# A fused Mamba, attention and MLP kernel: side work in the scan later, convolution biases on ScalarE, attention in two sets of four banks

## The chip, the cores and the metric

The kernel runs on one core of a Trainium2 chip. The metric is the device time of one execution in microseconds (us). One launch computes the whole reference for both batch entries.

## The reference, cut

The input is 2 sequences of 1024 rows of 128 features. All arithmetic of the kernel is fp32 but for some small operands of matmuls in bf16.

```python
def _L0_attn_ref(x, ...):
    # mamba_block
    xz = rmsnorm(x, norm_m_w) @ in_proj_w.T            # 128 -> 512
    x_ssm, z = jnp.split(xz, 2, axis=-1)
    x_ssm = silu(causal depthwise conv of 4 taps(x_ssm) + conv_b)
    ssm_p = x_ssm @ x_proj_w.T                         # B (16), C (16), dt (1)
    delta = softplus(dt_raw @ dt_w.T + dt_b); A = -exp(A_log)
    # for each t: h = exp(delta*A)*h + delta*B*x ; y = sum over 16 states of h*C
    y = selective_scan(x_ssm, delta, A, Bp, Cp, D_skip) # + x * D_skip
    h = x + (y * silu(z)) @ out_proj_w.T
    # attention_block: 4 heads of 32, 2 key/value heads, causal softmax, then SwiGLU of 341
    ...
x = _layernorm(x + _L0_attn_ref(x, ...), axis=-1)
x = _layernorm(x + _L0_ffn_ref(x, ...), axis=-1)       # 128 -> 512, gelu, -> 128
```

## The kernel before

Features lie on the partitions, time on the free axis. A loop runs over the two batch entries; in it the 1024 time steps are two chunks c of CT = 512, so a full tile is 128x512 and fills one of the eight PSUM banks. The order of every engine is written out by hand, and engines meet through counting semaphores (the dictionary S). An engine never passes an instruction that waits.

**Mamba.** In-projection and convolution are four accumulating matmuls per half of the 256 channels (`conv`, line 992); u counts the halves of both chunks. Half 1 of chunk 0 is convolved on VectorE instead. The bias of the convolution enters as a matmul with one row (`conv_bias`, line 984) ahead of the four. ScalarE takes a tanh of the bank (`tanh_x`), VectorE multiplies (`gate_x`, line 683) to get SiLU.

**The scan** handles 32 pairs k: state n = k mod 16 of chunk k // 16, both channel halves. For each pair TensorE spreads a row of B and one of C over the partitions (line 1022, `spread_b` and `row`); ScalarE exponentiates the decays (line 490) and stores the rows of C (line 450) and, for the ten pairs in POOL_PAIRS, of B (line 458); VectorE multiplies the drive (line 756) unless the pair is in POOL_PAIRS, where GpSimd does it (line 342), and runs two scans (line 803); GpSimd multiplies states by C (line 356, `hc_sb`); TensorE sums these products over the states into the two banks of `Y_BANK` (`sums(k - 2)`, line 1063). `skip(c)` (line 1052) opens these banks with x * D_skip. Rows use one bank, so each row matmul waits for ScalarE's store of the row before. Side work stands at chosen k: delta of chunk 1, gates of z, and of chunk 0 `finish_y` (line 762, y * silu(z)), `out_proj`, `add_mamba` (line 767), the norm, q and k.

**Attention.** Scores are computed twice. First near-diagonal units w = 0 to 11 (`scores`, line 1164; 128 queries by up to 512 keys, four heads in four banks), each reduced to row maxima by VectorE (`head_max`, line 842). Then the transposed scores (`scores_t(g)`, line 1199, g = 0 to 3 for chunk 0 and 4 to 11 for chunk 1) with the maxima subtracted through a small matmul (line 1203), exponentiated on ScalarE (line 563), and multiplied with the values and with ones (`weighted`, line 1221). `max_rows` turns the maxima into rows. `inverse_sum` and `weighted_values` (line 877) finish a chunk. After it come output projection, SwiGLU, layer norm, MLP and layer norm.

## Time and profile before

| | us |
|---|---|
| three runs | 557.92, 561.93, 563.78 |
| median | 561.93 |
| profiled execution | 564.43 |
| its span, first to last instruction | 562.6 |
| TensorE matmul busy | 450.0 (80%) |
| VectorE busy | 379.3 (67%) |
| ScalarE busy | 293.3 (52%) |
| GpSimd busy | 226.7 (40%) |

Times below count from the start of the span. The two batch entries follow each other: VectorE's instruction ahead of the scan (line 742) starts at 33.44 us in the first and at 306.71 us in the second, so one entry takes 273.3 us. In the first entry the scan runs to 162.7 us, the attention to about 243 us, and SwiGLU, layer norms and MLP to about 287 us. The second goes through the same at the same distances. PEclk in the page is TensorE's granted clock as a share of 2.4 GHz.

### The profile page before, as it was taken

How to read it: one execution, taken by the hardware profiler on the slowest of the kernel's cores; microseconds unless marked ns; L12 is line 12 of the kernel's file. 1: busy time of each engine (PE TensorE's matmuls, PEld its weight loads, DVE VectorE, ACT ScalarE, POOL GpSimd, SP SyncE). 2: the span in 40 equal slices, each digit the busy share in tenths (PEclk: the TensorE clock that was granted, in tenths of full speed). 3: DMA queues.
4: the chain of work that ended last, by engine and by line, in shares of the span. 5: the costliest groups of instructions: out<-in, count | busy, mean ns of one | idle time of the engine just before them, and what ended most of it. 6: DMA issues, size and time to landing. Idle time of an engine off the chain costs nothing. (4 is left out here: it accounts for less than half of the span.)

```text
span 562.6 us, 6400 instructions
## 1 busy us (share of the span) xinstructions
PE 450.0 (80%) x1788; PEld 185.5 (33%) x1788; DVE 379.3 (67%) x407; ACT 293.3 (52%) x519; POOL 226.7 (40%) x119
## 2 busy tenths in 40 slices
PE   3859878597887689989986897767788866998885
PEld 1314232232333233333632333222333333323335
DVE  3487999969966713754257799987799565166514
ACT  4345976645722035764816478674574101566482
POOL 3416899986940000000000579998698000000010
PEclk9777989988999768999979598998999977889999
DMA  6000000000000000001010000000000000000011
GB/s 231 0 0 1 1 1 0 1 1 0 1 2 0 1 0 1 2 1 37 2 42 0 1 2 0 0 1 1 0 0 1 1 1 0 1 1 2 0 37 39
DMA packets 1768, 5.82 MB, mean 10 GB/s; under 512 B 320, under 2 KB 320, under 8 KB 1600
## 3 DMA queue, kind: packets, MB, share of 16 engines
q1 hardware_dynamic: 1728, 5.34, 2.7%
q8 instruction: 18, 0.29, 0.2%
q14 instruction: 22, 0.18, 0.1%
HBM read 4.29 MB, written 1.05 MB: 9 GB/s over the span
## 5 line engine op out<-in xcount | busy, mean ns | idle before, releaser
L356 POOL TENSOR_TENSOR hc_sb<-state_sb,crow_sb 128x1024 f32<-128x1024 f32 x62 | 146.1, 2367 | 95.3 <-DVE state_sb L803 84.3
L1063 PE MATMUL ps<-hc_sb,c_sb 128*128 128x512 f32 x256 | 127.2, 622 | 5.6 <-POOL hc_sb L356 5.3
L490 ACT ACTIVATE ps<-delta_sb,nega_sb 128x512 f32<-128x512 f32 x128 | 85.9, 690 | 48.7 <-DVE state_sb L803 41.3
L361 POOL TENSOR_TENSOR delta_sb<-delta_sb,b_sb 128x512 f32<-128x512 f32 x4 | 4.1, 1037 | 211.5 <-DVE delta_sb L937 211.5
L1022 PE MATMUL ps<-bc_sb,selbc_sb 96*128 96x512 bf16 x128 | 47.7, 408 | 49.1 <-DVE drive_sb L756 19.0
L563 ACT ACTIVATE state_sb<-ps 128x512 f32<-128x512 f32 (+3 forms) x96 | 39.3, 497 | 57.5 <-PE ps L1209 50.5
L1063 PEld LDWEIGHTS ps<-hc_sb,c_sb 128*128 128x128 f32 x256 | 48.5, 197 | 50.3 <-issue 37.8
L756 DVE TENSOR_TENSOR drive_sb<-du_sb,ps 128x1024 f32<-128x1024 f32 x44 | 53.6, 1218 | 9.8 <-PE ps L1022 6.9
L803 DVE TENSOR_TENSOR_SCAN state_sb<-ps,drive_sb 128x512 f32<-128x512 f32 x48 | 55.5, 1205 | 3.2 <-ACT ps L490 3.2
L803 DVE TENSOR_TENSOR_SCAN state_sb<-ps,carry_sb,drive_sb 128x512 f32<-128x512 f32 x40 | 48.7, 1264 | 0.0
L1022 PEld LDWEIGHTS ps<-bc_sb,selbc_sb 96*128 96x128 bf16 x128 | 12.6, 99 | 105.6 <-ACT crow_sb L450 38.2
L342 POOL TENSOR_TENSOR pooldrive_sb<-du_sb,brow_sb 128x1024 f32<-128x1024 f32 x20 | 47.1, 2355 | 0.0
L450 ACT ACTIVATE crow_sb<-ps 128x512 f32<-128x512 f32 x62 | 36.1, 583 | 7.6 <-PE ps L1022 7.6
L1199 PE MATMUL ps<-l_sb,delta_sb 32*128 32x512 f32 (+3 forms) x192 | 33.1, 607 | 7.5 <-DVE negmax_sb L842 5.8
L1164 PE MATMUL ps<-delta_sb,l_sb 32*128 32x512 f32 (+3 forms) x192 | 25.6, 635 | 10.2 <-DVE farmax_sb L842 3.6
L992 PE MATMUL ps<-xn_sb,wconv_sb 128*128 128x512 f32 x48 | 33.3, 859 | 0.0
L920 DVE TENSOR_TENSOR hc_sb<-hc_sb,state_sb 128x2048 f32<-128x2048 f32 (+3 forms) x14 | 25.7, 1834 | 11.2 <-ACT state_sb L563 11.0
L803 DVE TENSOR_TENSOR_SCAN state_sb<-ps,carry_sb,pooldrive_sb 128x512 f32<-128x512 f32 x24 | 29.4, 1268 | 0.9 <-ACT ps L490 0.9
L458 ACT ACTIVATE brow_sb<-ps 128x512 f32<-128x512 f32 x20 | 11.9, 597 | 33.7 <-PE ps L1022 33.7
L877 DVE TENSOR_TENSOR l_sb<-rstd_sb,ps 128x512 f32<-128x512 f32 x4 | 2.7, 687 | 39.1 <-ACT rstd_sb L573 39.1
L842 DVE TENSOR_REDUCE negmax_sb<-ps 128x4 f32<-128x512 f32 (+3 forms) x16 | 23.8, 1485 | 3.8 <-PE ps L1168 3.7
L968 PE MATMUL ps<-sq_sb,c_sb 128*128 128x512 f32 x36 | 20.1, 657 | 6.6 <-DMA c_sb<-cst 6.6
(166 smaller groups left out, 660.9 us busy)
## 6 DMA issues: line engine op xcount, KB each, us to landing
x_sb<-x SPq DMA_DIRECT2D x3, 512.0 KB, 3.5
w_sb<-wts SPq DMA_DIRECT2D x1, 1365.0 KB, 9.4
out<-out_sb SPq DMA_DIRECT2D x4, 256.0 KB, 2.1
state_sb<-convw SPq DMA_DIRECT2D x1, 640.0 KB, 7.1
c_sb<-cst SPq DMA_DIRECT2D x1, 337.0 KB, 5.4
w_sb<-wts SPq DMA_DIRECT2D x1, 314.0 KB, 5.7
b_sb<-b SPq DMA_DIRECT2D x1, 0.5 KB, 6.8
```

The lines of the kernel that those rows point to most:

```text
L342: nc.gpsimd.tensor_tensor(pooldrive_sb[:, slot:slot + 2, :], du_sb[:, p // NSTATE, :, :], twice(brow_sb[:, m % NBROW, :]), ALU.mult).then_ ...
L356: nc.gpsimd.tensor_tensor(hc_sb[:, slot:slot + 2, :], state_sb[:, st:st + 2, :], twice(crow_sb[:, k % NCROW, :]), ALU.mult).then_inc(S["hc ...
L450: nc.scalar.activation(crow_sb[:, k % NCROW, :], bank(ROW_BANK_S), ACT.Copy).then_inc(S["row_stored"], 1)
L490: nc.scalar.activation(decay(2 * k + h), delta_sb[:, c, h, :], ACT.Exp, scale=nega_sb[:, NSTATE * h + n:NSTATE * h + n + 1]).then_inc(S["d ...
L563: nc.scalar.activation(pt_sb[:, v // 4 % 2, h, q0:CT], bank(st_bank(v), q0, CT), ACT.Exp).then_inc(S["probs_ready"], 1)
L756: nc.vector.tensor_tensor(drive_sb[:, slot:slot + 2, :], du_sb[:, k // NSTATE, :, :], twice(bank(b_bank(j))), ALU.mult).then_inc(S["drive_ ...
L803: nc.vector.tensor_tensor_scan(state_sb[:, i % NST, :], decay(i), d, first, ALU.mult, ALU.add).then_inc(S["state_ready"], 1)
L920: nc.vector.tensor_tensor(probsum_sb[:, :, q0:CT], probsum_sb[:, :, q0:CT], probs, ALU.add).then_inc(S["probsum_ready"], 1)
L992: last = mm(bank(IN_BANK[u]), wconv_sb[:, j, 128 * half:128 * half + 128], xn_sb[:, c * CT + j:c * CT + j + CT], start=False, stop=(j == D ...
L1022: return mm(to, selbc_sb[0:96, n, :], bc_sb[0:96, c, :], start=True, stop=True)
L1063: mm(bank(Y_BANK + h), C("ident"), hc_sb[:, (2 * k + h) % NHC, :], start=False, stop=(k % NSTATE == NSTATE - 1)).then_inc(S["hc_summed"], 1)
L1199: mm(bank(st_bank(v), q0, CT), k_sb[rows, j * 128:(j + 1) * 128], q_sb[rows, at], start=True, stop=False)
```

## The change

It consists of five parts.

1. The one-row bias matmuls go. `tanh_x` adds half the bias inside its tanh, and a second ScalarE instruction (Identity, in place in the PSUM bank) adds the bias before `gate_x` reads the bank. Of these there are three per batch entry, for u = 0, 2 and 3.
2. `skip` no longer opens the banks of y. The first `sums` of each chunk does; `skip(0)` is issued at k = 7 instead of 1, `skip(1)` at k = 26 instead of behind pair 18's row.
3. Side work for chunk 1 stands one pair later on most engines. `finish_y(0, h)` now follows the scan of pair 18 for the same h. `out_proj(0)` stands one pair earlier on TensorE (k = 20), `add_mamba(0)` one later on VectorE (k = 22), the first norm two later (k = 27).
4. The first unit of scores is issued ahead of `out_proj(1)`, and its maxima ahead of `add_mamba(1)`.
5. Units of maxima and chunk 0's transposed scores take turns in banks 0 to 3 and 4 to 7. All exponentials of chunk 0 come before its products with the values: four slots hold them (`probs`), where there were two. The products with the values for chunk 0 use banks 2 and 3.

```diff
-        ROW_BANK = [0, 5]
-        V_BANK = 2
-        MEANSQ = [4, 5, 3, 2, 7, 7, 6, 7, 1, 0]
+        ROW_BANK = [5, 1]
+        PV_BANK, DEN_BANK = [2, 6], [3, 7]
+        UNIT_BANK = [0, 0, 0, 0, 0, 4, 4, 0, 0, 4, 4, 4]
+
+        def probs(g):
+
+            return crow_sb if g == 2 else pooldrive_sb if g == 3 else pt_sb[:, g % 2, :, :]
+
+        V_BANK = 4
...
                     act.wait_ge(S["inproj_ready"], count("inproj_ready", u + 1))
-                    nc.scalar.activation(thx_sb[:, u // 2, u % 2, :], bank(IN_BANK[u]), ACT.Tanh,
-                                         scale=0.5).then_inc(S["tanh_ready"], 1)
+                    h = u % 2
+                    nc.scalar.activation(thx_sb[:, u // 2, h, :], bank(IN_BANK[u]), ACT.Tanh, scale=0.5,
+                                         bias=cbh_sb[:, h:h + 1])
+                    nc.scalar.activation(bank(IN_BANK[u]), bank(IN_BANK[u]), ACT.Identity,
+                                         bias=W("cb", h, h + 1)).then_inc(S["tanh_ready"], 1)
 
...
-                    if k == 12:
+                    if k == 13:
                         tanh_z(5)
-                    if k == 14:
+                    if k == 15:
                         tanh_z(6)
...
-                        act.wait_ge(S["pv_ready"], count("pv_ready", v // 4 - 1))
+                    if c == 1:
+                        act.wait_ge(S["pv_ready"], count("pv_ready", v // 4 - 3 if v < 24 else v // 4 - 1))
                     if v >= 24:
                         act.wait_ge(S["probsum_ready"], count("probsum_ready", v // 4 - 5))
-                    nc.scalar.activation(pt_sb[:, v // 4 % 2, h, q0:CT], bank(st_bank(v), q0, CT),
+                    nc.scalar.activation(probs(v // 4)[:, h, q0:CT], bank(st_bank(v), q0, CT),
                                          ACT.Exp).then_inc(S["probs_ready"], 1)
...
                 for v in range(16):
                     exponential(v)
-                    if v == 3:
-                        store_max_rows(1)
+                store_max_rows(1)
                 inverse_sum(0)
...
-                    if k in (1, 2):
-                        gate_x(k + 1)
-                    if k == 6:
+                        if k == 18:
+                            finish_y(0, h)
...
                         bc_parts(1)
-                    if k in (10, 12, 14, 16):
-                        gate_z(4 + (k - 10) // 2)
-                    if k == 18:
-                        finish_y(0, 0)
-                        finish_y(0, 1)
-                    if k == 21:
+                    if k in (11, 13, 15, 17):
+                        gate_z(4 + (k - 11) // 2)
+                    if k == 22:
...
                 finish_y(1, 1)
+                head_max(0)
                 add_mamba(1)
-                head_max(0)
                 head_max(1)
+                head_max(2)
                 attention_norm(1)
-                head_max(2)
+                head_max(3)
                 store_k1()
-                head_max(3)
...
-                def conv_bias(u):
-
+                def conv(u):
+
+                    c, half = u // 2, u % 2
+                    pe.wait_ge(S["xn_ready"], count("xn_ready", c + 1))
                     if u == 0:
                         pe.wait_ge(S["log_ready"], count("log_ready", 2))
-                    if u >= 2:
+                    else:
                         pe.wait_ge(S["gated_ready"], count("gated_ready", 2))
-                    mm(bank(IN_BANK[u]), cbrow_sb[:, 128 * (u % 2):128 * (u % 2) + 128], onerow_sb[:, :], start=True,
-                       stop=False)
-
-                def conv(u):
-
-                    c, half = u // 2, u % 2
-                    pe.wait_ge(S["xn_ready"], count("xn_ready", c + 1))
                     for j in range(DCONV):
                         last = mm(bank(IN_BANK[u]), wconv_sb[:, j, 128 * half:128 * half + 128],
-                                  xn_sb[:, c * CT + j:c * CT + j + CT], start=False, stop=(j == DCONV - 1))
+                                  xn_sb[:, c * CT + j:c * CT + j + CT], start=(j == 0), stop=(j == DCONV - 1))
                     last.then_inc(S["inproj_ready"], 1)
...
 
                 def skip(c):
-
-                    if c == 0:
+                    for h in range(NH):
+                        mm(bank(Y_BANK + h), wdsk_sb[:, h, :], xs_sb[:, c, h, :], start=False, stop=False)
+
+                def sums(k):
+
+                    if k < NPAIR - 1:
+                        pe.wait_ge(S["hc_ready"], count("hc_ready", k + 1))
+                    if k == 0:
                         pe.wait_ge(S["bcrest_ready"], count("bcrest_ready", 1))
                         pe.wait_ge(S["dtpre_ready"], count("dtpre_ready", 2))
                     for h in range(NH):
-                        if c == 1:
+                        if k == NSTATE:
                             pe.wait_ge(S["y_ready"], count("y_ready", h + 1))
-                        mm(bank(Y_BANK + h), wdsk_sb[:, h, :], xs_sb[:, c, h, :], start=True, stop=False)
-
-                def sums(k):
-
-                    if k == NSTATE:
-                        skip(1)
-                    if k < NPAIR - 1:
-                        pe.wait_ge(S["hc_ready"], count("hc_ready", k + 1))
-                    for h in range(NH):
                         if k == NPAIR - 1:
                             pe.wait_ge(S["lasthc_ready"], count("lasthc_ready", h + 1))
...
                         conv(3)
-                    if k == 1:
-                        skip(0)
                     if k >= 2:
                         sums(k - 2)
-                    if k == 3:
+                    if k in (7, 26):
+                        skip(k // NSTATE)
+                    if k == 4:
                         x_proj_dt(1)
...
+                    if k == 20:
                         out_proj(0)
                     if k == 24:
                         meansq(count, 2)
...
-                    i, k0, k1, k = near_unit(w)
+                    i, k0, k1 = near_unit(w)
+                    k = UNIT_BANK[w]
                     if w == 0:
                         pe.wait_ge(S["q_stored"], count("q_stored", 1))
                         pe.wait_ge(S["k_stored"], count("k_stored", 1))
-                        pe.wait_ge(S["y_ready"], count("y_ready", 4))
-                    elif w < 4:
-                        pe.wait_ge(S["headmax_ready"], count("headmax_ready", w))
+                        pe.wait_ge(S["drive_ready"], count("drive_ready", vector_pairs(NPAIR)))
+                        pe.wait_ge(S["lasthc_ready"], count("lasthc_ready", 2))
                     elif w == 4:
                         pe.wait_ge(S["q_stored"], count("q_stored", 2))
                         pe.wait_ge(S["k_stored"], count("k_stored", 2))
+                        pe.wait_ge(S["headmax_ready"], count("headmax_ready", 4))
+                    elif w == 5:
                         pe.wait_ge(S["v_stored"], count("v_stored", 1))
+                        pe.wait_ge(S["maxrow_stored"], count("maxrow_stored", 1))
+                    elif w == 7:
+                        pe.wait_ge(S["probs_ready"], count("probs_ready", 4))
+                    elif w == 9:
+                        pe.wait_ge(S["probs_ready"], count("probs_ready", 8))
                     else:
-                        pe.wait_ge(S["headmax_ready"], count("headmax_ready", w - 1))
-                    if w == 6:
-                        pe.wait_ge(S["maxrow_stored"], count("maxrow_stored", 1))
...
                     at = slice(c * CT + q0, (c + 1) * CT)
+                    if g < 3:
+                        pe.wait_ge(S["headmax_ready"], count("headmax_ready", 2 * g + 5))
                     if g == 0:
-                        pe.wait_ge(S["headmax_ready"], count("headmax_ready", 12))
+                        pe.wait_ge(S["maxrow_stored"], count("maxrow_stored", 1))
+                    if g == 3:
+                        pe.wait_ge(S["probs_ready"], count("probs_ready", 12))
                     if g == 4:
                         pe.wait_ge(S["maxrow_stored"], count("maxrow_stored", 2))
-                        pe.wait_ge(S["probs_ready"], count("probs_ready", 16))
+                        pe.wait_ge(S["headmax_ready"], count("headmax_ready", 12))
+                    if g == 5:
+                        pe.wait_ge(S["attn_stored"], count("attn_stored", 1))
                     for h in range(HEADS):
                         v = 4 * g + h
-                        if 5 <= v < 16:
-                            pe.wait_ge(S["probs_ready"], count("probs_ready", v - 4))
-                        elif v >= 22:
+                        if v >= 22:
                             pe.wait_ge(S["probs_ready"], count("probs_ready", v - 5))
...
                        stop=True).then_inc(S["centered_ready"], 1)
 
-                for w in range(2):
-                    scores(w)
+                scores(0)
+                out_proj(1)
+                scores(1)
                 meansq(count, 3)
                 scores(2)
+                scores(3)
                 q_proj(1)
                 k_proj(1)
-                scores(3)
                 values()
                 scores(4)
+                max_rows(0)
                 scores(5)
-                max_rows(0)
-                for w in range(6, 12):
-                    scores(w)
                 scores_t(0)
+                scores(6)
+                scores(7)
+                scores_t(1)
+                scores(8)
+                scores(9)
+                scores_t(2)
+                scores(10)
+                scores_t(3)
+                scores(11)
+                weighted(0)
+                weighted(1)
+                weighted(2)
                 max_rows(1)
-                scores_t(1)
-                weighted(0)
-                scores_t(2)
-                weighted(1)
-                scores_t(3)
-                weighted(2)
+                weighted(3)
...
 
 def st_bank(v):
 
-    return v % 5 if v < 16 else (v - 16) % 6
+    return (0, 4, 0, 0)[v // 4] + v % 4 if v < 16 else (4, 5, 0, 1, 2, 3)[(v - 16) % 6]
 
```

**TensorE, around pair 18.** Before: the last row of C for pair 19, then `skip(1)` (line 1052) with its waits for `finish_y`, the sums of pair 16, and pair 21's row of B.

```order
L1022 MATMUL ps<-bc_sb,selbc_sb 128x512 [waits bcparts_ready,row_stored]
L1051 ISA
L1052 MATMUL ps<-xs_sb,wdsk_sb 128x512 [waits y_ready]
L1051 REGISTER_ALU
L1052 MATMUL ps<-xs_sb,wdsk_sb 128x512 [waits y_ready]
L1059 REGISTER_ALU
L1063 MATMUL ps<-hc_sb,c_sb 128x512 [waits hc_ready]
L1063 MATMUL ps<-hc_sb,c_sb 128x512
L1030 REGISTER_ALU
L1022 MATMUL ps<-bc_sb,selbc_sb 128x512 [waits drive_ready]
```

After: line 1021 is the spread, line 1059 the sums.

```order
L1021 MATMUL ps<-bc_sb,selbc_sb 128x512 [waits bcparts_ready,row_stored]
L1050 REGISTER_ALU
L1056 ISA [waits hc_ready]
L1059 MATMUL ps<-hc_sb,c_sb 128x512 [waits y_ready]
L1056 REGISTER_ALU
L1059 MATMUL ps<-hc_sb,c_sb 128x512 [waits y_ready]
L1029 REGISTER_ALU
L1021 MATMUL ps<-bc_sb,selbc_sb 128x512 [waits drive_ready]
```

The waits for y stand at the sums themselves, and the two matmuls of `skip` are gone from this place.

**VectorE, pair 18.** Before: the two scans (line 803), both products for y (line 762), the next pair.

```order
L803 SCALAR_TENSOR_TENSOR state_sb<-ps,carry_sb,drive_sb 128x512 [waits carry_ready,decay_ready]
L793 REGISTER_ALU
L803 SCALAR_TENSOR_TENSOR state_sb<-ps,carry_sb,drive_sb 128x512 [waits carry_ready,decay_ready]
L762 TENSOR_TENSOR dt_sb<-zs_sb,ps 128x512 [waits hc_summed] x2
L789 REGISTER_ALU [waits drive_ready]
```

After: line 808 is the scan, line 767 the product.

```order
L808 SCALAR_TENSOR_TENSOR state_sb<-ps,carry_sb,drive_sb 128x512 [waits carry_ready,decay_ready]
L767 TENSOR_TENSOR dt_sb<-zs_sb,ps 128x512 [waits hc_summed]
L798 REGISTER_ALU
L808 SCALAR_TENSOR_TENSOR state_sb<-ps,carry_sb,drive_sb 128x512 [waits carry_ready,decay_ready]
L767 TENSOR_TENSOR dt_sb<-zs_sb,ps 128x512 [waits hc_summed]
L794 REGISTER_ALU [waits drive_ready]
```

Each product follows the scan of its own half.

**TensorE, attention.** Before: the last two units of maxima, and only then the first transposed scores (line 1199).

```order
L1164 MATMUL ps<-delta_sb,l_sb 128x512 [waits headmax_ready]
L1164 MATMUL ps<-delta_sb,l_sb 128x512 x3
L1158 REGISTER_ALU
L1164 MATMUL ps<-delta_sb,l_sb 128x512 [waits headmax_ready]
L1164 MATMUL ps<-delta_sb,l_sb 128x512 x3
L1168 MATMUL ps<-maskb,identb 128x128 x4
L1188 REGISTER_ALU
L1199 MATMUL ps<-l_sb,delta_sb 128x512 [waits headmax_ready]
L1199 MATMUL ps<-l_sb,delta_sb 128x512 x3
L1203 MATMUL ps<-mrow_sb,onesb 128x512 x4
L1209 MATMUL ps<-identb,maskb 128x128 x4
```

After: line 1161 is `scores`, line 1200 `scores_t`. This is transposed group 0 behind unit 5, then units 6 and 7.

```order
L1185 REGISTER_ALU
L1200 MATMUL ps<-l_sb,delta_sb 128x512 [waits maxrow_stored,headmax_ready]
L1200 MATMUL ps<-l_sb,delta_sb 128x512 x3
L1204 MATMUL ps<-mrow_sb,onesb 128x512 x4
L1210 MATMUL ps<-identb,maskb 128x128 x4
L1157 REGISTER_ALU
L1161 MATMUL ps<-delta_sb,l_sb 128x512 [waits headmax_ready]
L1161 MATMUL ps<-delta_sb,l_sb 128x512 x3
L1153 ISA
L1161 MATMUL ps<-delta_sb,l_sb 128x256 [waits probs_ready]
L1161 MATMUL ps<-delta_sb,l_sb 128x256 x3
L1165 MATMUL ps<-maskb,identb 128x128 x4
```

The group of transposed scores now waits for the maxima of unit 4 alone (banks 0 to 3), and unit 7 waits for ScalarE's first four exponentials.

## Rows read from the trace of the kernel before

**Rows 1.** Busy time by stretch, first batch: PE, PEld, DVE, ACT, POOL, clock.
```profile
71.70:116.20 44.50, 32.70 (x73) 12.79 (x74) 41.44 (x38) 29.04 (x54) 44.45 (x20) 0.92 0.00 1
116.20:162.70 46.50, 38.38 (x93) 14.69 (x92) 39.67 (x35) 26.55 (x44) 37.19 (x16) 0.96 0.00 0
162.70:216.40 53.70, 42.32 (x312) 18.55 (x310) 25.02 (x22) 11.12 (x26) 0.00 (x0) 0.84 0.00 1
```

**Rows 2.** What VectorE waited for, 42 to 163 us: total, times, longest.
```profile
DVE xs_sb L683 <- ACT l_sb L404: 3.0, 1, 3.0
DVE zs_sb L767 <- PE ps L1071: 2.8, 1, 2.8
DVE drive_sb L756 <- PE ps L1022: 2.7, 1, 2.7
DVE state_sb L803 <- ACT ps L490: 2.1, 5, 0.7
DVE zs_sb L690 <- ACT zs_sb L409: 1.7, 2, 0.9
DVE e_sb L824 <- ACT ps L378: 1.0, 1, 1.0
```

**Rows 3.** What GpSimd waited for from TensorE, 42 to 163 us.
```profile
POOL hc_sb L356 <- PE ps L1063: 3.2, 2, 1.8
```

**Rows 4.** Timeline (start us, us, engine, line): start of the first entry.
```profile
13.47 1.63 PE L984 MATMUL ps<-onerow_sb,cbrow_sb 1*128 1x512 f32 x2
...
21.68 0.60 ACT L404 ACTIVATE l_sb<-ps 128x512 f32<-128x512 f32 x1 [8.46 <-PE ps L992]
```

**Rows 5.** Timeline: the one-row matmul ahead of the fourth convolution.
```profile
40.24 2.07 PE L984 MATMUL ps<-onerow_sb,cbrow_sb 1*128 1x512 f32 x2
```

**Rows 6.** Timeline: line 708 before the scan and inside it.
```profile
31.53 0.74 DVE L708 SCALAR_TENSOR_TENSOR bc_sb<-bc_sb,c_sb,bcrest_sb 96x512 bf16<-96x512 bf16 x1
...
78.94 2.65 DVE L708 SCALAR_TENSOR_TENSOR bc_sb<-bc_sb,c_sb,bcrest_sb 96x512 bf16<-96x512 bf16 x1
```

**Rows 7.** Timeline: VectorE's scans of pair 18, and TensorE behind them.
```profile
109.29 2.45 DVE L803 TENSOR_TENSOR_SCAN state_sb<-ps,carry_sb,drive_sb 128x512 f32<-128x512 f32 x2
...
112.38 3.27 PE L1052 MATMUL ps<-xs_sb,wdsk_sb 128*128 128x512 f32 x4 [2.19 <-DVE dt_sb L762]
...
115.44 2.34 PE L1063 MATMUL ps<-hc_sb,c_sb 128*128 128x512 f32 x4
...
125.24 1.88 PE L1071 MATMUL ps<-dt_sb,wout_sb 128*128 128x512 f32 x4
```

**Rows 8.** Timeline: attention of the first entry, 180 to 218 us.
```profile
180.58 2.29 DVE L842 TENSOR_REDUCE farmax_sb<-ps 128x4 f32<-128x2048 f32 x1 [0.86 <-PE ps L1164]
...
196.37 2.28 DVE L842 TENSOR_REDUCE negmax_sb<-ps 128x4 f32<-128x2048 f32 x1
...
198.71 2.09 PE L1199 MATMUL ps<-l_sb,delta_sb 32*128 32x512 f32 x8 [2.92 <-DVE negmax_sb L842]
...
205.54 1.94 PE L1221 MATMUL ps<-state_sb,vt_sb 128*32 128x512 f32 x8
...
216.34 2.04 ACT L563 ACTIVATE state_sb<-ps 128x512 f32<-128x512 f32 x4
...
216.46 0.69 DVE L877 TENSOR_TENSOR l_sb<-rstd_sb,ps 128x512 f32<-128x512 f32 x1 [17.10 <-ACT rstd_sb L573]
```

**Rows 9.** Timeline: TensorE late in attention, granted clock 1.00.
```profile
228.37 1.14 PE L1199 MATMUL ps<-l_sb,delta_sb 32*128 32x512 f32 x8
...
229.33 0.40 PE L1203 MATMUL ps<-mrow_sb,onesb 2*128 2x512 bf16 x4
...
229.99 1.06 PE L1221 MATMUL ps<-state_sb,vt_sb 128*32 128x512 f32 x8
```

**Rows 10.** Busy time in two stretches of attention, clock third from last.
```profile
184.00:188.00 4.00, 3.04 (x20) 1.53 (x20) 2.20 (x1) 0.00 (x0) 0.00 (x0) 0.58 0.00 0
...
200.00:204.00 4.00, 4.00 (x26) 2.34 (x20) 0.00 (x0) 2.52 (x5) 0.00 (x0) 0.50 0.00 0
```

110 lines of the change are left out of this document (52 added, 58 removed).

## The prediction

> **What bounds the kernel now.** I first read the busy shares: no engine is busy throughout, so the bound has to be found stage by stage, and the two batch entries are alike. I then cut the first entry into stretches [rows 1]. From 71.7 to 116.2 us GpSimd is busy for 44.45 of 44.5 us: nothing else can be gained there. From 116.2 to 162.7 us it is busy for 37.19 of 46.5 us, and VectorE for 39.67: neither is full, so they wait for something. In the attention up to 216.4 us nobody is full; TensorE has 42.32 of 53.7 us at a mean clock of 0.84, VectorE 25.02 and ScalarE 11.12, so the phases run one after the other.
>
> The list of VectorE's waits inside the scan [rows 2] gives 13.3 us in six causes. GpSimd's waits for sums are 3.2 us [rows 3].
>
> **The change part by part**, per batch entry.
>
> *Start of the entry.* The bias matmul of 1.63 us stands ahead of the convolution that the first tanh waits 8.46 us for [rows 4]. Without it the convolution ends 1.6 us earlier. ScalarE adds an Identity pass, which no row shows; the nearest is a tanh of the same bank, 0.60 us [rows 4], and from below it costs no less than a fixed part, so I take 0.6. Behind the tanh stands the second tanh, which moves with it. Net gain 1.0 us (bounds 0.5 and 1.6).
>
> *Fourth convolution (k = 0).* Its bias matmul takes 2.07 us [rows 5]. Behind the convolution TensorE has the row of C that ScalarE needs before it can do tanh and the decays of pair 3; VectorE waits 3.0 us for that tanh [rows 2]. Now the row comes 2.07 us earlier, and `gate_x(3)` stands behind pair 3's scans, so pair 3 no longer waits for it. Against it stand the two Identity passes, 0.6 us each, of which the second lies in this path. `skip(0)`, two matmuls, leaves the place too. By this pair 3's scans end 2.3 us earlier; the moved gate of 0.7 us then takes some back. I take 2.0 us (1.0 to 3.0). The GpSimd-bound stretch starts that much earlier and passes it on whole.
>
> *One pair later on most side work.* This changes who waits: 1.7 us for tanh of z [rows 2] should vanish, since TensorE's matmul and ScalarE's tanh gain a pair of distance. The stretch is GpSimd-bound, so only VectorE gets ahead. At pair 7 ScalarE now has relu and a table load together; the work of VectorE between (a drive, two scans, round_u) covers them. I count 0.5 us (−1 to 1.7).
> The last step of B and C, line 708, moves from pair 10 to 11. It took 0.74 us ahead of the scan and 2.65 us inside it [rows 6]. The Trainium skill's page "SBUF — State Buffer" (Who interferes with whom) says that a VectorE instruction with two SBUF inputs shuts out, or is shut out by, a GpSimd instruction that reads SBUF. The trace agrees in kind: the slow one ran while GpSimd was full. By that rule the move could cost or give 1.9 us according to where GpSimd stands; that is up to 3.8 us over both entries, a total of 529.4 us were VectorE the bound there. I leave the term at zero since GpSimd is as full at pair 11 as at 10, and VectorE is not the bound there.
>
> *Pair 18.* Before, VectorE's product for y released TensorE at 112.38 us, which then did skip (3.27 us) and the sums of pair 16 to 117.78 us [rows 7]; only behind them came pair 21's row of B, for which VectorE waited 2.7 us [rows 2]. The order now lets half 0 go one scan (half of the 2.45 us for two [rows 7]) earlier and drops skip. Two sum pairs of matmuls at the speed of [rows 7] end at about 114.7 us, 3 us earlier. The wait of 2.7 us goes, GpSimd's wait of up to 1.8 us [rows 3] also.
>
> *Output projection of chunk 0.* It ran at 125.24 to 127.12 us [rows 7], and VectorE waited 2.8 us for it [rows 2]. Now TensorE has it one pair earlier and VectorE one later. I followed TensorE's queue: sums of 16 to 114.7, then pairs 19 and 20 with 1.7 us of sums each and rows between, projection 119.8 to 121.5, pair 23's row of B at about 121.9, while VectorE wants it at 121.4. So a new wait of 0.5 us, late next, takes the place of 2.8. The norm's wait of 1.0 us goes as well; `skip(1)` at pair 26, 1.9 us like the four records of the projection [rows 7], is covered by TensorE's slack there, and would cost its 1.9 us without. Sum of these two parts: 2.7 + 2.8 + 1.0 − 0.5 = 6.0 us (3 to 6.8).
>
> GpSimd could become the bound: it has 2.0 us of head start and 9.3 us of idle time [rows 1], so at most 11 us can go; my 8.5 leaves it just beneath. I take the scan at 2.0 + 0.5 + 6.0, less 0.5 for waits I did not find: **8.0 us**, between 3 and 10.
>
> *Attention, first part.* The first unit ahead of the projection brings ScalarE's log 1 us forward, but TensorE's fixed sequence behind it gives 0.4 us at unit 4, whose maxima would start at 180.1 instead of 180.58 us [rows 8].
>
> *Attention, the turn.* Before, eight reductions run to 198.65 us; then transposed group 0 at half clock, 2.09 us for its first eight records against 1.14 at full [rows 8, 9], products of 1.94 us at half clock, and the chunk's last value at 216.46 us; VectorE stood idle 17.10 us. ScalarE starts group 4's exponentials at 216.34 us. After: a transposed group costs 1.14 + 0.40 us, and a mask of as much as the second, less overlap, at full clock [rows 9], the narrower ones less, 5.7 us for the four. I laid them between the units with each wait of the order: group 0 at 182.5, unit 6's maxima 185.6 to 187.9, group 1 at 188.0, unit 8's 190.9 to 193.2, group 2 at 193.3, unit 10's 196.2 to 198.5, unit 11's 200.1 to 202.4. So the reductions end 3.8 us later. But exponentials are then done (the last at 197.8 us), and what is left is products and ones of groups 0 to 2 from 200.1 us, 4.3 us (2 x 1.06 for the widest [rows 9]), the rows of maxima 0.4, group 3's 0.6, then log and exp of the inverse sum, two ScalarE passes of 0.6 us like that of [rows 4]: group 4's exponentials at 206.8 us, 9.5 us earlier. With the 0.4 above contained, and the following groups at their old pace, the gain is 9.5 us at full clock.
>
> *The clock.* Half clock stood in two stretches, 0.58 and 0.50 [rows 10], behind sparse work. TensorE gaps of 1 to 1.5 us remain at the end of the new turn, so one dip is likely; all products at half clock would cost 3.8 us (1.94 against 1.06 us for eight [rows 8, 9]). Against that, the old dip at 217 to 222 us may go, some 1.8 us. I take **9.0 us**, 5 to 11.
> The Trainium skill's page "TensorE: Matmul & The Clock Gate" (Part 1) has the array throttled by default and released by activity. By it the denser order would keep the full clock: 9.5 us, and 524.6 us in all; were a gap enough to halve the products, 5.7 us and 532.2 us. The trace shows either level close to the other [rows 9, 10].
>
> *Setup.* VectorE copied the bias row once; that and a smaller load give 0.3 us, once.
>
> **Sum.** Per entry 1.0 + 8.0 + 9.0 = 18.0, twice 36.0, plus 0.3: 36.3 us. The profiled execution of 564.43 us would come to 528.1; the median of 561.93 us is 2.5 us beneath it, so I expect **525.6 us**.
>
> **The rivals.**
> A: *the scan's waits only move.* TensorE is at 38.38 of 46.5 us in the second stretch [rows 1], and one more late row of B per side step would hold VectorE as before. For it: the one-bank row chain is untouched. Against: the 3.27 us of skip really leave the place. Scan gain 3 us instead of 8: 535.6 us.
> B: *the turn costs what it gives.* Reductions wait for transposed groups, and ScalarE's exponentials hold units 7 and 9. If TensorE is at half clock from 182 us to the end of the products, its work there, about 18 us by the full-clock durations [rows 9] (five units at 1.1 to 1.5, four transposed groups 5.7, products 5), doubles, and gaps of some 10 us absorb part; 8 us of the 9 are lost: 561.9 − 36.3 + 16 = 541.6 us. Against: the stretch is denser than before.
> C: *every wait goes and the clock stays up*: 1.5 + 10 + 11 = 22.5 per entry, 516.6 us.
> D, slower: *half clock through all of attention.* Place: the turn and all eight groups of chunk 1 at 2.6 us each (1.14 + 0.40 + 1.06 [rows 9]) with the two matmuls between them, some 42 us at full clock; price up to 30 us per entry on the path, less what gaps take. It decides from the point where more than 18 us per entry is lost, that is, where over 18 us of such work beyond the gaps runs at 1.2 GHz. All of it would give 561.9 − 36.3 + 60 = 586 us; the deciding middle, about 567 us. For it: the clock did halve in 8 us at a time [rows 10]. Against: 1.00 late in attention.
> That the order does not take effect can be left out: the lists of instructions show the turn.
>
> **How the numbers follow.** Forecast 0.54 (own range 519 to 533), A 0.16, B 0.12, C 0.12, A and B together (551 us) 0.03, D 0.03. From 516 to 545 us leaves 0.06 plus some tails out. A measurement tells 1% (5.6 us) from no change. Faster by over 1%: all but D and a part of A with B: 0.94; within 1%: 0.03; slower 0.03.
>
> **What the profile after would show.** In 42 to 163 us VectorE's waits for line 1067's projection and for the row of B behind pair 18 under 1 us each, and total waits under 6 us. GpSimd over 90% busy up to the scan's end. The last sums about 8 us earlier from the scan's start. The wait of `weighted_values` for the inverse sum below 5 us instead of 17.10, and ScalarE's first exponential of attention before the last reduction. Group 4's exponentials 25 to 28 us behind unit 4's maxima instead of 35.8. It would be wrong if ScalarE's side work (Identity, relu with a table load) held decays, if pair 26's skip did, or if the granted clock fell during the turn.

## The result

The kernel after took 529.14 us (median of 4 runs, 527.07 to 530.08), the kernel before 560.97 us in the same comparison (557.92 to 563.78). The ratio is 0.942, with a 95% interval of 0.937 to 0.947: 31.8 us less, where I forecast 36.3. Faster by over 1%, and within the range of 516 to 545 us. The profiled execution took 529.21 us, its span 527.4 us, 35.2 us less than the span of the trace before.

The total hides that terms missed in opposite directions: the scan gave far less than forecast, the start and the turn more, and only because these nearly cancel did the time come this close. That part is luck. First the stretches of the first entry that answer to [rows 1]: GpSimd's full stretch, the rest of the scan, and the attention up to group 4's exponentials (columns: PE, PEld, DVE, ACT, POOL, granted clock).
```profile
70.50:117.40 46.90, 36.19 (x75) 13.08 (x76) 42.77 (x41) 30.19 (x55) 46.74 (x21) 0.87 0.00 1
117.40:158.60 41.20, 37.13 (x89) 15.61 (x88) 34.72 (x32) 22.79 (x38) 32.63 (x14) 0.94 0.00 0
158.60:199.60 41.00, 32.30 (x305) 14.50 (x303) 25.30 (x23) 11.28 (x25) 0.00 (x0) 1.00 0.00 1
```
The attention stretch shrank from 53.7 to 41.0 us, at a clock of 1.00 instead of 0.84. GpSimd's full stretch is 46.9 us long instead of 44.5, and behind it GpSimd is busy for 32.63 of 41.20 us, 79%.

What VectorE waited for in the scan, 38 to 158 us, the answer to [rows 2] (total, times, longest), and GpSimd's waits for TensorE, the answer to [rows 3]:
```profile
DVE state_sb L808 <- ACT ps L497: 5.6, 4, 3.2
DVE drive_sb L761 <- PE ps L1021: 4.7, 3, 3.6
DVE state_sb L808 <- POOL pooldrive_sb L346: 2.3, 1, 2.3
DVE drive_sb L761 <- DVE state_sb L808: 0.5, 1, 0.5
DVE zs_sb L695 <- ACT zs_sb L416: 0.3, 1, 0.3
```
```profile
POOL hc_sb L360 <- PE ps L1059: 2.0, 3, 1.2
```
The old waits for the gate, the projection, z and the norm are gone or small, but other waits, for ScalarE's decays and rows of B above all, took their place: 13.4 us stand here against 13.3 before. In the traces the stretches are, in us (start: when VectorE begins the first product of the scan, line 756 or 761; scan: from there to the first product for y of chunk 1; turn: from there to `weighted_values(0)`; first and second entry):

```
                     ratio to before      start    scan           turn
before               1                    34.8     129.4  129.3   52.3  52.3
after                0.942 (.937-.947)    30.2     128.5  128.3   40.7  40.7
e1_attention         0.958 (.955-.962)    35.9     129.2  128.7   42.3  42.3
e2_nobias            0.979 (.975-.983)    30.1     127.1  124.9   51.9  51.8
e3_scanorder         0.985 (.981-.990)    33.0     123.7  127.6   49.9  52.5
e4_dt_early          0.926 (.922-.930)    32.4     125.4  121.9   40.7  40.7
e5_warm18            0.919 (.915-.923)    30.1     121.6  121.6   40.7  40.7
e6_oproj_late        0.926 (.921-.930)    31.9     122.7  121.4   44.0  42.3
e7_delta8            0.922 (.917-.926)    30.7     121.4  119.3   40.7  40.7
e8_warm_start        0.933 (.927-.938)    32.1     120.8  125.1   40.7  40.7
e9_both              0.916 (.911-.921)    31.8     119.8  119.8   42.4  42.4
e10_warm_begin       0.913 (.908-.917)    31.7     119.1  119.5   40.7  40.7
e11_after_warm18     0.928 (.924-.933)    31.9     124.7  124.7   40.7  40.7
e12_warm4            0.926 (.921-.932)    30.0     123.0  122.1   40.7  40.7
```

So the turn gave 11.6 us per entry, the start of the first entry 4.6, and the scan, for which I forecast 8.0, gave 1.0. These make 29.7 of the 35.2 us between the two traces; the other 5.5 lie outside the columns, among them the start of the second entry. Each row of the table is one trace, so a difference in it holds only for that execution, while the ratios stand on all of them.

**The turn.** Unit 4's maxima, the first exponentials, the last reduction, and group 4's exponentials with the inverse sum's product, the answer to [rows 8]:
```profile
173.94 2.29 DVE L846 TENSOR_REDUCE farmax_sb<-ps 128x4 f32<-128x2048 f32 x1 [1.34 <-PE ps L1161]
...
177.85 2.07 ACT L569 ACTIVATE state_sb<-ps 128x512 f32<-128x512 f32 x4 [3.01 <-PE ps L1210]
...
193.09 2.29 DVE L846 TENSOR_REDUCE negmax_sb<-ps 128x4 f32<-128x2048 f32 x1 [1.56 <-PE ps L1165]
...
199.33 0.69 DVE L881 TENSOR_TENSOR l_sb<-rstd_sb,ps 128x512 f32<-128x512 f32 x1 [3.23 <-ACT rstd_sb L579]
...
199.60 2.07 ACT L569 ACTIVATE state_sb<-ps 128x512 f32<-128x512 f32 x4 [0.31 <-PE ps L1204]
```
The first exponentials start 15 us ahead of the last reduction, `weighted_values` waits 3.23 us instead of 17.10, and group 4's exponentials come 25.7 us behind unit 4's maxima.

**The start.** The first convolution, for [rows 4]; in the trace before the same eight records took 6.54 us, from 15.03 us on:
```profile
12.74 3.60 PE L991 MATMUL ps<-xn_sb,wconv_sb 128*128 128x512 f32 x8
```

**The scan.** Two new stalls. The first I call the stall at pair 5: VectorE waits, ahead of the scans of pair 6, for decays that stand on ScalarE behind pair 5's `absolute(1)`, which waits for chunk 1's dt from TensorE (line 1009):
```profile
49.17 0.61 PE L1021 MATMUL ps<-bc_sb,selbc_sb 96*128 96x512 bf16 x2 [1.46 <-DVE drive_sb L761]
...
50.69 3.27 PE L1059 MATMUL ps<-hc_sb,c_sb 128*128 128x512 f32 x4
...
53.76 2.23 PE L1009 MATMUL ps<-xs_sb,wdt_sb 128*128 128x512 f32 x4
...
56.02 1.45 ACT L433 ACTIVATE l_sb<-ps,w_sb 128x512 f32<-128x512 f32 x2 [3.33 <-PE ps L1009]
...
58.09 2.34 DVE L808 TENSOR_TENSOR_SCAN state_sb<-ps,drive_sb 128x512 f32<-128x512 f32 x2 [3.15 <-ACT ps L497]
```
TensorE had paused for 1.46 us; then four records of sums took 3.27 us and four of dt 2.23, where other places show 1.88: half clock. At TensorE's pairs 19 to 21 it is the same: sums at half clock, then the projection (at full clock again), and only behind them the row of B for pair 23, for which VectorE waits 3.63 us:
```profile
113.63 3.62 PE L1059 MATMUL ps<-hc_sb,c_sb 128*128 128x512 f32 x4
...
117.47 2.79 PE L1059 MATMUL ps<-hc_sb,c_sb 128*128 128x512 f32 x4
...
120.10 1.88 PE L1067 MATMUL ps<-dt_sb,wout_sb 128*128 128x512 f32 x4
...
121.82 0.60 PE L1021 MATMUL ps<-bc_sb,selbc_sb 96*128 96x512 bf16 x2
...
122.24 1.22 DVE L761 TENSOR_TENSOR drive_sb<-du_sb,ps 128x1024 f32<-128x1024 f32 x1 [3.63 <-PE ps L1021]
```

### The profile page after: what moved, and what is told of

The parts are those of the page before. It is cut to its first block and busy times, and to the rows that moved or that the text cites. A ratio compares the mean times of both kernels' runs of the same rounds, so it can differ in the third digit from the quotient of the medians.

```text
span 527.4 us, 6361 instructions
## 1 busy us (share of the span) xinstructions
PE 422.4 (80%) x1776; PEld 177.9 (34%) x1776; DVE 376.8 (71%) x407; ACT 298.9 (57%) x525; POOL 226.5 (43%) x118
## 5 line engine op out<-in xcount | busy, mean ns | idle before, releaser
L1059 PE MATMUL ps<-hc_sb,c_sb 128*128 128x512 f32 x256 | 137.0, 663 | 11.8 <-POOL hc_sb L360 8.8
L1059 PEld LDWEIGHTS ps<-hc_sb,c_sb 128*128 128x128 f32 x256 | 50.2, 205 | 62.2 <-issue 39.8
L761 DVE TENSOR_TENSOR drive_sb<-du_sb,ps 128x1024 f32<-128x1024 f32 x44 | 53.7, 1220 | 14.2 <-PE ps L1021 10.7
L569 ACT ACTIVATE state_sb<-ps 128x512 f32<-128x512 f32 (+3 forms) x80 | 35.6, 529 | 20.9 <-PE ps L1210 16.5
L1161 PE MATMUL ps<-delta_sb,l_sb 32*128 32x512 f32 (+3 forms) x192 | 22.3, 533 | 12.7 <-DVE negmax_sb L846 4.7
L924 DVE TENSOR_TENSOR hc_sb<-hc_sb,state_sb 128x2048 f32<-128x2048 f32 (+3 forms) x14 | 25.7, 1834 | 8.0 <-ACT state_sb L569 7.8
L1200 PE MATMUL ps<-l_sb,delta_sb 32*128 32x512 f32 (+3 forms) x192 | 26.0, 529 | 4.7 <-DVE farmax_sb L846 3.2
L846 DVE TENSOR_REDUCE farmax_sb<-ps 128x4 f32<-128x2048 f32 x8 | 18.3, 2292 | 12.7 <-PE ps L1161 12.7
L991 PE MATMUL ps<-xn_sb,wconv_sb 128*128 128x512 f32 x48 | 26.7, 708 | 0.0
```

What stands on the lines that cost most here:

```text
L569: nc.scalar.activation(probs(v // 4)[:, h, q0:CT], bank(st_bank(v), q0, CT), ACT.Exp).then_inc(S["probs_ready"], 1)
L761: nc.vector.tensor_tensor(drive_sb[:, slot:slot + 2, :], du_sb[:, k // NSTATE, :, :], twice(bank(b_bank(j))), ALU.mult).then_inc(S["drive_ ...
L846: nc.vector.tensor_reduce(to, banks(UNIT_BANK[w], HEADS)[:, :, 0:k1 - k0], AX.X, ALU.max, negate=True).then_inc(S["headmax_ready"], 1)
L991: last = mm(bank(IN_BANK[u]), wconv_sb[:, j, 128 * half:128 * half + 128], xn_sb[:, c * CT + j:c * CT + j + CT], start=(j == 0), stop=(j = ...
L1059: mm(bank(Y_BANK + h), C("ident"), hc_sb[:, (2 * k + h) % NHC, :], start=(k % NSTATE == 0), stop=(k % NSTATE == NSTATE - 1)).then_inc(S["h ...
L1200: mm(bank(st_bank(v), q0, CT), k_sb[rows, j * 128:(j + 1) * 128], q_sb[rows, at], start=True, stop=False)
```

## The experiments

**One part of the change at a time.** Each kernel is the one before with one of the three parts. Their edits, in short:

```diff
 # e1_attention
-                for w in range(2):
-                    scores(w)
+                scores(0)
+                out_proj(1)
+                scores(1)
...
 # e2_nobias
-                conv_bias(0)
...
 # e3_scanorder
-                    if k == 3:
+                    if k in (7, 26):
+                        skip(k // NSTATE)
+                    if k == 4:
                         x_proj_dt(1)
...
```

> The kernel before with the new attention alone (bank sets, the turn, first unit ahead of the projection). Theory 1, the three parts add up: the stretch from the first product for y of chunk 1 to group 4's exponentials was 52.2 us before and 41.0 after, and the rest of the entry up to the next one's convolution gave some 1.7 more, so 11.2 to 12.9 us per entry, 22 to 26 in all: about 537 us. Theory 2, the attention was helped by a TensorE that the new scan kept at full clock: without it a stretch of half clock stands in the attention and the gain is near my forecast of 9 per entry or less, 543 us or more.

> The kernel before without the one-row matmuls alone (Identity passes and a bias operand in their place); order of the scan and attention as before. Theory 1: the start of the entry gives what the two traces show, 4.6 us in the first entry and 3.0 in the second, since the convolution runs at full clock in the trace after (3.60 us against 6.54 for eight records); the scan itself gives at most 2, so 552 to 554 us. Theory 2: the full clock there came from elsewhere (the work ahead of the entry) and the matmuls give only their own 1.6 us less the Identity pass of 0.65, 1.0 per entry: 559 us.

> The kernel before with the new order inside the scan alone (side work one pair later, finish_y between the scans of pair 18, skip at pairs 7 and 26, projection of chunk 0 a pair earlier), one-row matmuls kept. Theory 1, the order itself gives almost nothing since each wait removed is paid again at pair 5 (3.15 us) and at pair 23's row of B (3.6 us): within 1.5 us per entry of before, 558 to 563 us. Theory 2, the order gives the forecast 6 us per entry and something else took it in the full change: 549 us.

Measured: 540.9, 552.4 and 555.6 us against 565.2 for before on that chip, 0.958, 0.979 and 0.985. The attention alone gives 10.0 us per entry in the turn, 1.6 less than in the full change: a stretch of half clock on the projection of q (2.02 us for two records against 1.08 in after) stands there:
```profile
175.83 2.02 PE L1099 MATMUL ps<-e_sb,wq_sb 128*128 128x512 f32 x2
```
In all it is 24 us less, as theory 1 had it. Of theory 2 it shows the stretch of half clock, at a price of 1.6 us, but not its cause: e9_both below has the new scan and the same stretch. The bias matmuls alone give 2.1% (1.7 to 2.5), nearly 12 us, more than theory 1's 7 to 9. The order of the scan alone gives 5.7 us in the first entry's scan and 1.6 in the second's; theory 1 had at most 1.5, theory 2 had 6. At 78 to 88 us of the scan the granted clock is 0.50 in the second entry and 0.89 in the first. The three ratios multiply to 0.924; the full change reached 0.942. So some 10 us were lost between the parts, and the traces put them in the scan: alone, order and bias matmuls gave 14.0 us over both scans, together 1.9.

In e3_scanorder the pause ahead of pair 4 was 0.85 us and no half clock followed; dt and VectorE's wait at pair 5:
```profile
52.43 0.61 PE L1020 MATMUL ps<-bc_sb,selbc_sb 96*128 96x512 bf16 x2 [0.85 <-DVE drive_sb L755]
...
55.67 1.88 PE L1008 MATMUL ps<-xs_sb,wdt_sb 128*128 128x512 f32 x4
...
59.65 2.34 DVE L802 TENSOR_TENSOR_SCAN state_sb<-ps,drive_sb 128x512 f32<-128x512 f32 x2 [1.45 <-ACT ps L490]
```
The wait is 1.45 us, not 3.15. So the order is the same and the price another: in after TensorE paused for 1.46 us there, and half clock followed. That the pause is longer because the one-row matmul [rows 5] is gone was not tested by itself.

**dt back at pair 3.**

```diff
-                    if k == 4:
+                    if k == 3:
                         x_proj_dt(1)
-                    if k == 5:
+                    if k == 4:
                         x_proj_bc(1)
```

> The kernel after with chunk 1's x_proj of dt at pair 3 and of B and C at pair 4, one pair earlier on TensorE alone, as before the change. Theory 1: ScalarE no longer waits 3.3 us for dt at pair 5, VectorE's wait of 3.15 us there goes, and GpSimd's full stretch, which passes a head start on whole, begins 1 to 3 us sooner: 1 to 3 us per entry, 523 to 527 us. Theory 2: TensorE's half clock there moves the wait to the row behind it, and nothing is gained: 528 to 530 us.

Measured 522.8 us, 0.926: 1.6 points under after, about what the parts had lost together. The wait for decays at pair 5 is gone. The first product by C of pair 10 starts at 46.4 us of the scan instead of 49.6 (second entry against the first of after), that of pair 17 at 72.3 instead of 75.5: GpSimd is full between them and passes the 3.2 us on whole. The two scans of this kernel differ by 3.4 us, though the instructions are the same; what differs is the clock at 80 to 88 us of the scan:
```profile
112.30:120.30 8.00, 8.00 (x13) 3.55 (x14) 4.85 (x5) 4.80 (x8) 7.16 (x4) 0.62 0.01 2
365.70:373.70 8.00, 7.96 (x22) 3.17 (x20) 7.17 (x7) 5.12 (x9) 8.00 (x4) 1.00 0.01 2
```

**The clock, the queue, GpSimd's first step, and the start.** All four on top of e4_dt_early.

```diff
 # e5_warm18: keep_busy(3) ahead of row c and ahead of sums, k in (18, 19)
+                def keep_busy(n):
+                    for _ in range(n):
+                        mm(bank(3), selbc_sb[0:96, 0, :], selbc_sb[0:96, 0:4, :]...)
 # e6_oproj_late
-                    if k == 20:
+                    if k == 21:
                         out_proj(0)
 # e7_delta8
-                    if k in (9, 10, 11, 12):
-                        delta1(k - 9)
+                    if k in (8, 10, 11, 12):
+                        delta1((8, 10, 11, 12).index(k))
 # e8_warm_start, ahead of the entry's first wait for xn
+                for _ in range(2):
+                    mm(bank(2), C("ident"), c_sb[:, 0:CT], start=True, stop=True)
```

> The kernel with dt at pair 3 (label e4_dt_early), and twelve extra bf16 matmuls of 512 columns into the free bank 3 in TensorE's pauses at pairs 18 and 19, three ahead of each row of C and three ahead of each pair of sums; nobody reads them. Theory 1, half clock behind these pauses is what makes pair 23's row of B late: two windows of 4 us at 0.50 stand at 80 to 88 us of the scan in both entries of after and in one of e4_dt_early, whose other entry is without them and has a scan of 121.9 us against 125.4. Then the granted clock stays above 0.9 from pair 18 to 23, VectorE's wait of 3.6 us there is under 1, and the first entry's scan takes 121 to 123 us: 2 to 5 us in all beneath e4_dt_early, ratio to before 0.917 to 0.923. Theory 2, the row is late because the projection stands ahead of it in TensorE's queue, whatever the clock: the wait stays over 2 us and the extra matmuls add up to 1 us per entry: ratio 0.926 to 0.930.

> The kernel with dt at pair 3 (label e4_dt_early), and chunk 0's output projection at pair 21, behind pair 23's row of B, as before the change, while VectorE still adds it at pair 22. Theory 2 of e5_warm18, the queue: the row of B comes 1.7 us earlier, the wait of 3.6 us falls to 1.9 or less and the add at pair 22 waits up to 1 us instead: 0 to 3 us in all beneath e4_dt_early, ratio 0.921 to 0.926. Theory 1, the clock: the dip stays where it is, the row still comes 2 us or more late, and the projection at half clock becomes VectorE's next wait: the ratio stays at 0.926, within 0.004.

> The kernel with dt at pair 3 (label e4_dt_early), and GpSimd's first step of chunk 1's delta at pair 8 as before, instead of pair 9. Theory 1: GpSimd's stretch without a pause begins with that step, so at pair 8 it fills the 1.4 us for which GpSimd waits for pair 8's scans: 1 to 1.4 us per entry, 2 to 3 in all, ratio 0.921 to 0.924. Theory 2: the exponentials and round_u of chunk 1 are late by a pair in the new order, so the step makes GpSimd wait at pair 8 or VectorE is the bound there: within 0.003 of 0.926.

> The kernel with dt at pair 3 (label e4_dt_early), and two extra fp32 matmuls of 512 columns into the free bank 2 while TensorE waits 1.4 to 2.2 us for the first normalized x of an entry; nobody reads them. Theory 1, the gain at the start of the entry (4.6 and 3.0 us in after, forecast 1.0) is mostly TensorE's clock in the first convolution: with TensorE kept busy the eight records take 3.6 us in both entries, and the first drive product comes at 30.2 us as in after instead of 32.35 in e4_dt_early: 1 to 3 us in all less, ratio 0.921 to 0.925. Theory 2, the clock there does not depend on the pause ahead of it: the records still take 4.5 us or more in one entry, and the extra matmuls hold the first real one by up to 0.5 us: ratio 0.926 to 0.928.

e5_warm18: 0.919, and both scans 121.6 us, as theory 1 had it. The same stretch in both entries:
```profile
110.10:118.10 8.00, 7.51 (x20) 2.96 (x19) 7.40 (x7) 4.39 (x8) 8.00 (x4) 1.00 0.00 0
359.70:367.70 8.00, 7.50 (x20) 2.96 (x19) 7.40 (x7) 4.39 (x8) 8.00 (x4) 1.00 0.00 0
```
In the first entry VectorE's waits for rows of B fell from 5.5 us in four places to 2.2 in three, the longest from 3.7 to 0.9. Matmuls that nobody reads made the scan faster, so the clock held it. The Trainium skill's page "TensorE: Matmul & The Clock Gate" (Part 1) says that the default state is throttled and that activity releases the throttle; this run agrees, 1.00 against 0.50 to 0.62 in the same place.

e6_oproj_late: 0.926, which both theories allow, so the waits have to tell. Both entries still dip there (0.50 and 0.55), as the theory of the clock had it, but the row of B no longer comes 2 us late. VectorE's wait for it in the first entry, in e4_dt_early and then here, behind the same four records of sums at 3.62 us:
```profile
121.31 1.22 DVE L761 TENSOR_TENSOR drive_sb<-du_sb,ps 128x1024 f32<-128x1024 f32 x1 [3.66 <-PE ps L1021]
```
```profile
118.97 1.22 DVE L761 TENSOR_TENSOR drive_sb<-du_sb,ps 128x1024 f32<-128x1024 f32 x1 [1.79 <-PE ps L1021]
```
The wait fell by 1.9 us, as the theory of the queue had it, the add at pair 22 did not wait, and the first scan came to 122.7 us with the dip in place, against 125.4. So the stall has two causes, the clock and the projection ahead of the row, and removing either takes away half of it or more. The total shows no gain, since the turns dipped too (44.0 and 42.3 us); whether the later projection brings that about, no run shows.

e7_delta8: 0.922, as theory 1 had it, though the intervals of this run and e4_dt_early overlap. In the entries without a dip at pair 18 the scan is 119.3 against 121.9 us, 2.6 us less and more than the 1.4 expected: VectorE's wait of 2.3 us for GpSimd's product of pair 15 is gone there as well.

e8_warm_start: 0.933 (0.927 to 0.938), above what either theory gave, though its interval overlaps that of e4_dt_early, with runs from 520.9 to 527.8 us. The trace is of one of the faster ones. The convolution took 3.60 us in both entries, but it started at 13.84 us, where e5_warm18, without these two matmuls, had 12.64, and the work behind it then ran at half clock:
```profile
13.84 3.60 PE L991 MATMUL ps<-xn_sb,wconv_sb 128*128 128x512 f32 x8
...
22.20 2.77 PE L1015 MATMUL ps<-xs_sb,wbc_sb 128*96 128x512 f32 x4
```
The four records of line 1015 took 2.77 us instead of 1.88, and the scan started at 32.1 us, against 32.4 in e4_dt_early. That the extra matmuls moved the dip there is not shown: the first entry of e7_delta8, without them, has one at the same place (3.19 us for these four). Neither theory foresaw this, and why the total is not lower stays open.

**Both causes, and each of them on the kernel after.** e9_both joins the edits of e5 and e7; e10_warm_begin adds to it

```diff
+                keep_busy(8)
                 pe.wait_ge(S["bcparts_ready"], count("bcparts_ready", 1))
...
+                keep_busy(12)
                 if 1 not in POOL_PAIRS:
                     spread_b(1)
+                keep_busy(5)
```

e11_after_warm18 is after with e5's edit alone, and e12_warm4 adds to that

```diff
+                    if k == 4:
+                        pe.wait_ge(S["gated_ready"], count("gated_ready", 3))
+                        keep_busy(6, 1)
```

> Dt at pair 3, the twelve extra matmuls at pairs 18 and 19 and GpSimd's first delta step at pair 8 together. Theory 1, the head start of GpSimd and the clock are two causes that add: e7_delta8 without a dip of the clock had a scan of 119.3 us, so both entries come to 119 to 120 us, 2 us each beneath e5_warm18 (121.6): ratio to before 0.912 to 0.916. Theory 2, GpSimd has the 1.4 us anyway later in the scan: the ratio stays at e5_warm18's 0.9186 within 0.002.

> As e9_both, and 25 further bf16 matmuls of 512 columns into free bank 3 in the three pauses of TensorE at the begin of the scan (8 ahead of the wait for B and C, 12 ahead of the second row of B, 5 ahead of the third), where every kernel so far had 0.50 for 8 us. If the clock stays up, the convolution of pair 0 takes 3.6 us instead of 7.0 and the row of C behind it comes 3 us earlier: scan 1 to 3 us shorter per entry, ratio 0.004 to 0.010 beneath e9_both. If VectorE is the bound there (its waits for ScalarE in the first three pairs are 1.3 and 0.4 us only), the gain is under 1 us per entry: within 0.003 of e9_both.

> The kernel after with the twelve extra matmuls at pairs 18 and 19 alone; dt stays at pair 4. Theory 1, two separate causes took the scan's gain: the stall at pair 5 (some 3 us per entry, e4_dt_early) and the half clock behind pair 18 (some 3.5 us, the two entries of e4_dt_early apart): the dip at 80 to 88 us of the scan goes, its scan comes from 128.4 to 124.5 to 126 us in both entries, ratio 0.928 to 0.934 against 0.942. Theory 2, one cause: the late stretch of GpSimd behind the stall at pair 5 brings the dip about, and the extra matmuls alone give nothing: 0.940 to 0.944.

> As e11_after_warm18 (dt still at pair 4), and six more bf16 matmuls of 512 columns into free bank 1 in TensorE's pause of 1.46 us ahead of pair 4's work, which is followed by half clock in after and in e11_after_warm18 (sums of 3.27 us and dt of 2.23 us instead of 1.88 each), while e3_scanorder, whose pause there was 0.85 us, had full clock and a wait of VectorE of 1.45 us instead of 3.15. Theory 1, half of the stall at pair 5 is the clock and the other half the place of dt: the wait falls to 1.3 to 1.6 us, the scan from 124.7 to about 123.0 us, the ratio from 0.928 to 0.923 to 0.926. Theory 2, the stall is the place of dt alone: wait of 3 us and ratio as in e11_after_warm18.

e9_both: scans 119.8 us twice, ratio 0.916, as theory 1 had it at its upper end (the turn fell back to 42.4 us, with half clock on the projection of q as in e1_attention). The ratio alone can't be told from e5_warm18's 0.919; the scans, 1.8 us shorter in both entries, are what shows that the two causes add.

e10_warm_begin: 514.3 us, 0.913, the fastest of all, and faster than both kernels of the change. The clock in the first 8 us of the first entry's scan is 1.00 instead of 0.53, yet the scan gained only 0.7 and 0.2 us, within what the second theory, VectorE as the bound, had. The ratio cannot be told from e9_both's.

e11_after_warm18: 124.7 us twice and 0.928, as the theory of two causes had it. Half clock behind pair 18 cost after 3.7 us in the first entry and 3.6 in the second, with the projection ahead of pair 23's row of B as it stands there.

e12_warm4: the extra matmuls fill the pause, and what follows is at full clock:
```profile
47.17 1.46 PE L1026 MATMUL ps<-selbc_sb 96*128 96x512 bf16 x6
...
50.49 1.88 PE L1065 MATMUL ps<-hc_sb,c_sb 128*128 128x512 f32 x4
...
52.21 1.88 PE L1009 MATMUL ps<-xs_sb,wdt_sb 128*128 128x512 f32 x4
...
56.19 2.34 DVE L808 TENSOR_TENSOR_SCAN state_sb<-ps,drive_sb 128x512 f32<-128x512 f32 x2 [1.46 <-ACT ps L497]
```
The wait at pair 5 is 1.46 us as in e3_scanorder, the first scan is 123.0 us, the ratio 0.926, whose interval takes in e11_after_warm18's 0.928: of the stall's 3.15 us, 1.7 were the clock, and the rest the place of dt. From pair 6 to pair 20 the scans of the first entry start some 1.7 us earlier, counted from the scan's start, than in e11_after_warm18: GpSimd's full stretch hands it on.

## Why the prediction was right, and where it failed

**Start of the entry, forecast 1.0 us (0.5 to 1.6).** Too small. The Identity pass was priced right (0.65 us in after). What I left out is the clock: the convolution's eight records ran mostly at half clock before (6.54 us) and at full clock in after (3.60). Over all traces and both entries they took 5.2 to 6.5 us with the one-row matmuls and 3.6 to 4.7 without, and the first entry's scan started at 34.8, 35.9 and 33.0 us with them and at 30.0 to 32.4 us in the eleven without. That the one-row matmul itself lets the clock fall is a likely reading, not a shown one.

**Scan, forecast 8.0 us (3 to 10): the mis-sized term.** Measured 1.0, beneath my bounds. Cut at the scans of pair 18, which start 74.5 us into the scan before and 75.7 in after, the forecast was a gain of 2.5 us ahead of them and 6.0 behind, less 0.5 in all; measured were a loss of 1.2 and a gain of 2.1.

Behind pair 18 the step that failed is the one on the output projection: "a new wait of 0.5 us, late next". I walked TensorE's queue at full clock ("pairs 19 and 20 with 1.7 us of sums each", where after shows 3.62 and 2.79), and the row of B came 3.63 us late. e11_after_warm18 prices the clock at 3.7 us, so that this part gave 5.8 with it kept up; and e6_oproj_late shows that at the same half clock the wait is 1.8 us once the projection stands behind the row.

Ahead of pair 18 the miss is in the paragraph on the fourth convolution, where I said that GpSimd's full stretch starts earlier by the head start and passes it on whole. It passes on what reaches it, but the head start was 2.7 us at the scans of pair 5 and nothing at pair 6, since `absolute(1)` waits there for the dt that I had left out of the list of moved steps; moving it back gave 3.1 us (124.7 to 121.6). GpSimd's first delta step at pair 9 cost another 1.8 us (121.6 to 119.8): I took the move as free.

These three sum to 8.6 us per entry, and with them mended the scan is 9.6 us shorter than before. That is no proof of my 8.0: the extra matmuls also keep up a clock that was down in parts of the scan before ([rows 7], 3.27 us for four records of skip). What the runs do show is which steps took the gain away.

The step of line 708 (now 713) at pair 11 took 1.76 us instead of 2.65 [rows 6]; no run tells what that was worth.

**Attention, forecast 9.0 us (5 to 11).** Mechanism right in each sign that I named, size off: 11.6 us to `weighted_values`, and 11.2 to group 4's exponentials, where my walk ended; both are above the range's end. My walk at full clock gave 9.5, and I took half a microsecond off for a dip, while the stretch had none. The walk itself was 1.7 us short: unit 4's maxima came 1.1 us earlier instead of 0.4, and from there to group 4's exponentials it took 25.7 us, where I had 26.7. Where one dip came back, in e1_attention and e9_both, the gain to `weighted_values` was 10.0 and 9.9 us.

**The rivals.** A, that the scan's waits only move, is what happened there (forecast 3 us of gain for it, it was 1.0), and the time did not come to A's 535.6 us only because the start and the turn gave more than I had given them. B, C and D did not occur.

**The signs.** GpSimd over 90% busy to the scan's end, VectorE's waits under 6 us, the wait for the row of B under 1 us, the last sums 8 us earlier: all missed. The wait for the projection went, and those of attention all held. Of what I named as a sign of being wrong, decays held by ScalarE's side work did occur, though by `absolute(1)` waiting for dt and not by the Identity passes or the table load.

## What to carry to other kernels

When queued matmuls are walked through, walk them at both clock levels wherever TensorE pauses ahead of them: here the same four records took 1.9 or 3.6 us, which, with a projection queued ahead of it, turned a nearly covered row into a wait of 3.6 us. If a stretch is bound by an engine that is full, check that the head start gained ahead of it reaches its first instruction, and list every step that the new order moves. Parts that each help can undo each other; measuring them one by one found some 10 us here that the full change had lost.

## What the runs showed of the hardware

In after the granted clock was 0.50 from 110.2 to 118.2 us. Ahead of that TensorE had three pauses of 0.77 to 1.20 us, with sums and rows between them. Twelve bf16 matmuls that nobody reads, 0.27 us each, in and around these pauses kept it at 1.00, and gave 3.7 us in the first entry's scan and 3.6 in the second's (e11_after_warm18). They are no sure thing: two fp32 ones ahead of the first convolution brought no gain (e8_warm_start), and at the scan's start the higher clock gave only 0.7 and 0.2 us (e10_warm_begin). The two entries of one kernel, with the same instructions, can differ by 3.4 to 3.9 us in the scan according to whether a dip falls on its critical place (e4_dt_early, e3_scanorder).
